# Cross attention with 8-wide heads: head groups of 5, 5 and 6 in place of four groups of 4, and probabilities packed in 10 runs of 128 keys

### What is the reference?

```python
q = x @ Wq                      # (.., 128) as 16 heads of 8
k = context @ Wk                # 77 keys
v = context @ Wv
scores = einsum('bhqd,bhkd->bhqk', q, k) * 8 ** -0.5    # layer 3: masked
weights = softmax(scores, axis=-1)
out = einsum('bhqk,bhkd->bhqd', weights, v)
y = out.reshape(.., 128) @ Wo
# around it, the residual and the layer norm: x = layernorm(x + y)
```

### Which lines change?

The 16 heads are split into groups of 5, 5 and 6. The probabilities of a tile's 16 heads lie in one buffer of 1232 keys, padded to 1280, and are transposed in 10 runs of 128; a group turns 3, 3 and 4 of them, and a head may be split between two runs. The values of a run are placed in a 128x128 matrix with zeros in the columns of the heads that the run doesn't hold, and ten pairs of matmuls add up in one bank over all 128 columns. In layer 0 they are issued one run at a step. The placing takes one matmul pair for each head of each run, and the copy of a lane's output moves from step 2 to step 5.

```diff
@@ -743,22 +743,23 @@
     T = nt * P
-    HG = 4
-    SC = HG * CTX
-    GROUPS = H // HG
+    FIRST = (0, 5, 10, H)
+    GROUPS = len(FIRST) - 1
+    RUNS = -(-H * CTX // P)
+    RUN = tuple(a * CTX // P for a in FIRST[:-1]) + (RUNS,)
+    heads_of = [FIRST[g + 1] - FIRST[g] for g in range(GROUPS)]
+    runs_of = [RUN[g + 1] - RUN[g] for g in range(GROUPS)]
+    in_run = [[h for h in range(H) if h * CTX < (b + 1) * P and (h + 1) * CTX > b * P] for b in range(RUNS)]
     LC = len(L) * CTX
-    RUNS = -(-SC // P)
-    WIDE = HG * DH
-
-    BEFORE = HG * CTX - CTX
-    AFTER = RUNS * P
-
-    R = 7
+    AROUND = P
+    PLACES = 4
+
+    R = PER
     EVERY = 3
-    S = k.signals("kT_ps kT kblock kblock_pool v_ps v mover zeros placed_ps placed padded qT_ps qT mask scores max less exp sums inv norm pT_ps pT wv_ps outT y "
+    S = k.signals("kT_ps kT kblock kblock_pool v_ps v mover zeros no_values placed_ps placed padded qT_ps qT mask scores max less exp sums inv norm pT_ps pT wv_ps outT y "
@@ -776,13 +777,18 @@
         return u + 1 - (u + 1) // EVERY
+    def free(u):
+
+        before = u - PER
+        return before + 1 if unit(u)[1] == GROUPS - 1 else before + nt + 1
+
         return j - 1 if rest == 0 and 1 <= j <= len(L) else None
-    Y_AT, YT_AT, TURN_Y_AT, STEPS_AT, TURN_X_AT, X_AT = 7, 8, 9, (10, 11, 12, 13, 15), 17, 18
+    OUT_AT, Y_AT, YT_AT, TURN_Y_AT, STEPS_AT, TURN_X_AT, X_AT = 5, 7, 8, 9, (10, 11, 12, 13, 15), 17, 18
@@ -792,24 +798,30 @@
         V = k.tmp("values", [CTX, len(L), D])
-        mover = k.tmp("mover", [CTX, BEFORE + CTX + AFTER])
-
-        VA = k.tmp("placed_values", [P, RUNS, GROUPS, len(L), WIDE])
+        mover = k.tmp("mover", [CTX, AROUND + CTX + AROUND])
+
+        VA = k.tmp("placed_values", [P, RUNS, len(L), D])
         qT = [k.tmp(f"qT{j}", [P, T]) for j in L]
-        nmax = k.tmp("nmax", [P, R, HG]); sums = k.tmp("sums", [P, R, HG]); inv = k.tmp("inv", [P, R, HG])
-
-        pT = k.group["L2w1"][:, 0:2 * RUNS * T].rearrange("p (g b n) -> p g b n", g=2, b=RUNS)
-        outT = k.group["L2w2"][:, 0:2 * T].rearrange("p (g n) -> p g n", g=2)
-        runs = k.group["L2w2"][:, 2 * T:2 * T + R * RUNS * P].rearrange("p (r n) -> p r n", r=R)
-        prob = runs[:, :, 0:SC].rearrange("p r (h n) -> p r h n", h=HG)
+        small = [k.tmp(name, [P, R, max(heads_of)]) for name in ("nmax", "sums", "inv")]
+        nmax, sums, inv = ([t[:, u, 0:heads_of[u // nt]] for u in range(R)] for t in small)
+
+        pT = k.group["L2w1"][:, 0:2 * max(runs_of) * T].rearrange("p (g b n) -> p g b n", g=2, b=max(runs_of))
+        outT = k.tmp("outT", [P, 2, T])
         yT = k.tmp("yT", [P, T])
+        runs = k.tmp("prob", [P, nt, RUNS * P])
+        prob = [runs[:, u % nt, FIRST[u // nt] * CTX:FIRST[u // nt + 1] * CTX].rearrange("p (h n) -> p h n", n=CTX) for u in range(R)]
         if mask is not None:
-            mrow = k.tmp("mask_rows", [P, HG, CTX], BF16)
+            mrow = k.tmp("mask_rows", [P, max(heads_of), CTX], BF16)
         end = LaneEnd(k, S, st, io, y=y_bank, xT=y_bank)
+        def scored(u):
+
+            n = heads_of[unit(u)[1]]
+            return bank(u % 4)[:, 0:n * CTX].rearrange("p (h n) -> p h n", n=CTX)
+
         def placing(b):
-            return bank(6 + b % 2)[:, 0:GROUPS * len(L) * WIDE].rearrange("p (g j n) -> p g j n", g=GROUPS, j=len(L))
+            return bank(6 + b % 2)[:, 0:PLACES * len(L) * DH].rearrange("p (i j d) -> p i j d", i=PLACES, j=len(L))
@@ -845,21 +857,20 @@
                             pe.wait_ge(S["less"], others(before))
-                    ins = pe.matmul(bank(u % 4)[:, 0:SC], qT[j][:, t * P:(t + 1) * P],
-                                    kblock[j][:, HG * hg:HG * hg + HG, :].rearrange("p h n -> p (h n)"),
+                    ins = pe.matmul(scored(u), qT[j][:, t * P:(t + 1) * P], kblock[j][:, FIRST[hg]:FIRST[hg + 1], :],
                     if mask is not None:
-                        ins = pe.matmul(bank(u % 4)[:, 0:SC], k.one16[:, :], mrow[0:1, :, :].rearrange("p h n -> p (h n)"),
-                                        start=False, stop=True)
+                        ins = pe.matmul(scored(u), k.one16[:, :], mrow[0:1, 0:heads_of[hg], :], start=False, stop=True)
                         pe.wait_ge(S["pT"], u - 1)
-                    for b in range(RUNS):
-                        ins = pe.transpose(bank(4 + u % 2)[:, b * P:(b + 1) * P], runs[:, u % R, b * P:(b + 1) * P],
-                                           w["ident"])
+                    j, hg, t = unit(u)
+                    for b in range(runs_of[hg]):
+                        at = (RUN[hg] + b) * P
+                        ins = pe.transpose(bank(4 + u % 2)[:, b * P:(b + 1) * P], runs[:, t, at:at + P], w["ident"])
@@ -867,27 +878,25 @@
                         pe.wait_ge(S["placed"], b - 1)
-                    out = placing(b).rearrange("p g j (h d) -> p h g j d", h=HG)
-                    values = V[:, :, :].rearrange("p j (g h d) -> p h g j d", g=GROUPS, h=HG)
-                    for h in range(HG):
-                        at = BEFORE + b * P - h * CTX
-                        ins = pe.matmul(out[:, h], mover[:, at:at + P], values[:, h], start=True, stop=True)
+                    for i, h in enumerate(in_run[b]):
+                        at = AROUND + b * P - h * CTX
+                        ins = pe.matmul(placing(b)[:, i], mover[:, at:at + P], V[:, :, h * DH:(h + 1) * DH], start=True, stop=True)
                     ins.then_inc(S["placed_ps"], 1)
-                def weigh(g):
+                def weigh(g, b):
                     j, hg = divmod(g, GROUPS)
-                    pe.wait_ge(S["pT"], nt * (g + 1))
-                    if g == 0:
+                    if b == 0:
+                        pe.wait_ge(S["pT"], nt * (g + 1))
+                    if g == 0 and b == 0:
                         pe.wait_ge(S["placed"], RUNS)
-                    if hg == 0 and j >= 1:
+                    if hg == 0 and b == 0 and j >= 1:
                         pe.wait_ge(S["outT"], j)
-                    for b in range(RUNS):
-                        rows = min(P, SC - b * P)
-                        ins = pe.matmul(bank(6)[WIDE * hg:WIDE * hg + WIDE, 0:T], VA[0:rows, b, hg, j, :],
-                                        pT[0:rows, g % 2, b, :], start=(b == 0), stop=(b == RUNS - 1))
-                    ins.then_inc(S["wv_ps"], 1)
+                    i = RUN[hg] + b
+                    rows = min(P, H * CTX - i * P)
+                    pe.matmul(bank(6)[:, 0:T], VA[0:rows, i, j, :], pT[0:rows, g % 2, b, :],
+                              start=(i == 0), stop=(i == RUNS - 1)).then_inc(S["wv_ps"], 1)
@@ -904,11 +913,13 @@
                         scores(s + 6)
-                    if 0 <= s + 4 < RUNS:
-                        place(s + 4)
-                    g, rest = divmod(s - nt - 1, nt)
-                    if rest == 0 and 0 <= g < G:
-                        weigh(g)
+                    if s in (-4, -3):
+                        for b in range(RUNS * (s + 4) // 2, RUNS * (s + 5) // 2):
+                            place(b)
+                    g, b = divmod(s - nt - 1, nt)
+                    if 0 <= g < G:
+                        for i in range(b, runs_of[g % GROUPS], nt):
+                            weigh(g, i)
@@ -928,33 +939,39 @@
                         if u >= R:
-                            act.wait_ge(S["pT_ps"], u - R + 1)
+                            act.wait_ge(S["pT_ps"], free(u))
                             act.wait_ge(S["max"], u + 1)
-                            for h in range(HG):
-                                ins = act.activation(prob[:, u % R, h, :], bank(u % 4)[:, h * CTX:(h + 1) * CTX], ACT.Exp,
-                                                     bias=nmax[:, u % R, h:h + 1], accum_out=sums[:, u % R, h:h + 1])
+                            for h in range(heads_of[unit(u)[1]]):
+                                ins = act.activation(prob[u % R][:, h, :], bank(u % 4)[:, h * CTX:(h + 1) * CTX], ACT.Exp,
+                                                     bias=nmax[u % R][:, h:h + 1], accum_out=sums[u % R][:, h:h + 1])
                             act.wait_ge(S["less"], others(u))
-                            act.activation(prob[:, u % R, :, :], prob[:, u % R, :, :], ACT.Exp).then_inc(S["exp"], 1)
-                    if 0 <= s + 2 < RUNS:
-                        act.wait_ge(S["placed_ps"], s + 3)
-                        act.activation(VA[:, s + 2, :, :, :], placing(s + 2), ACT.Copy).then_inc(S["placed"], 1)
+                            act.activation(prob[u % R], prob[u % R], ACT.Exp).then_inc(S["exp"], 1)
+                    if s == -3:
+                        act.wait_ge(S["no_values"], 1)
+                    if s in (-3, -2):
+                        for b in range(RUNS * (s + 3) // 2, RUNS * (s + 4) // 2):
+                            act.wait_ge(S["placed_ps"], b + 1)
+                            n, h = len(in_run[b]), in_run[b][0]
```

(34 more changed lines are left out.)

### What did one profiled run look like?

One profiled execution on the slowest core, in us unless ns is written; L12 is line 12 of the kernel. 1 busy time (PEld: TensorE's weight loads), 2 busy tenths in 40 slices (PEclk: granted clock), 3 DMA queues, 4 the chain that ended last, 5 costly groups with the idle time before them and its releaser, 6 DMA issues. The chain is left out here.

```text
span 1018.8 us, 11405 instructions; the slowest of 8 cores (1013.0 to 1018.8 us)
## 1 busy us (share of the span) xinstructions
PE 773.7 (76%) x3714; PEld 486.4 (48%) x3716; DVE 577.0 (57%) x1639; ACT 356.4 (35%) x933; POOL 282.2 (28%) x320
## 2 busy tenths in 40 slices
PE   3679999698759589993995106479779999689792
PEld 2454444386638545543793004348633333346451
DVE  1866666356698877755504994654443322375334
ACT  2247666353321267760231103144311111134331
POOL 2354434211275244530902652300000000121020
PEclk9679999899779889995996656779959999879775
DMA  9100000000000060000003000000000000000000
GB/s 231 41 0 1 1 1 1 0 1 1 1 0 1 1 217 0 1 1 1 1 1 124 41 0 1 0 1 1 1 1 0 1 0 0 1 1 2 2 1 5
DMA packets 6686, 17.45 MB, mean 17 GB/s; under 512 B 1924, under 2 KB 5124, under 8 KB 5732
## 3 DMA queue, kind: packets, MB, share of 16 engines
q1 hardware_dynamic: 6628, 16.73, 5.5%
HBM read 16.60 MB, written 0.13 MB: 16 GB/s over the span
## 5 line engine op out<-in xcount | busy, mean ns | idle before, releaser
L293 POOL TENSOR_TENSOR stats<-stats,minus_half 128x4 f32<-128x4 f32 (+2 forms) x47 | 45.3, 979 | 427.1 <-DVE stats L267 351.4
L1033 POOL TENSOR_TENSOR in_L2w<-in_L2w,inv 128x308 f32<-128x308 f32 x72 | 50.3, 699 | 82.6 <-DVE inv L1005 80.1
L2580 DVE TENSOR_SCALAR hT<-psum,in_vec 128x512 f32<-128x512 f32 x32 | 24.0, 751 | 82.3 <-PE psum L2494 82.3
L2494 PE MATMUL psum<-xm,in_L2w 128*128 128x512 f32 x128 | 64.6, 640 | 0.4 <-DVE xm L2570 0.4
L2505 PE MATMUL psum<-hT,in_L2w 128*128 128x512 f32 x128 | 58.7, 603 | 0.0
L996 DVE TENSOR_REDUCE nmax<-psum 128x4 f32<-128x308 f32 x72 | 34.0, 472 | 42.6 <-PE psum L848 29.3
L848 PE MATMUL psum<-kblock,qT 128*128 128x308 f32 x144 | 54.8, 467 | 4.1 <-ACT in_L2w L935 1.6
L2534 ACT ACTIVATE hT<-psum,in_vec 128x512 f32<-128x512 f32 x32 | 22.0, 687 | 96.6 <-PE psum L2494 96.6
L1708 POOL TENSOR_TENSOR prob<-prob,inv 128x385 f32<-128x385 f32 (+1 forms) x48 | 41.9, 872 | 45.2 <-DVE inv L1688 45.1
L888 PE MATMUL psum<-in_L2w,placed_values 128*32 128x512 f32 (+3 forms) x120 | 52.3, 557 | 0.6 <-ACT in_L2w L951 0.6
L951 ACT ACTIVATE in_L2w<-psum 128x384 f32<-128x384 f32 x72 | 35.7, 500 | 38.4 <-PE psum L861 38.2
(11 more groups left out here) (511 smaller groups left out, 1946.0 us busy)
## 6 DMA issues: line engine op xcount, KB each, us to landing
in_L2w<-in_L2w_dram SPq DMA_DIRECT2D x2, 2048.0 KB, 12.9
in_L1wi<-in_L1wi_dram SPq DMA_DIRECT2D x1, 2048.0 KB, 9.8
in_L1wo<-in_L1wo_dram SPq DMA_DIRECT2D x1, 2048.0 KB, 16.2
in_L<-in_L_dram SPq DMA_DIRECT2D x1, 1988.0 KB, 10.9
in_L<-in_L_dram SPq DMA_DIRECT2D x1, 1280.0 KB, 20.4
in_L<-in_L_dram SPq DMA_DIRECT2D x1, 1028.0 KB, 13.3
X<-in_x_dram SPq DMA_DIRECT2D x4, 256.0 KB, 5.1
in_rows<-in_rows_dram SPq DMA_DIRECT2D x1, 644.0 KB, 7.9
```

The costliest lines, as they stand in the source:

```text
L293: pool.tensor_tensor(st[j][0:n_rows, 0:tiles, 9], st[j][0:n_rows, 0:tiles, 8], k.half[0:n_rows, 0:tiles], ALU.pow).then_inc(S["ln_rs"], 1)
L1033: pool.tensor_tensor(prob[:, u % R, :, :], prob[:, u % R, :, :], rep(inv[:, u % R, :], 2, CTX), ALU.mult).then_inc(S["norm"], 1)
L2494: pe.matmul(ps[j][:, 1 + f % 2, :], W1[:, e, f * P:(f + 1) * P], xm[j][:, :], start=True, stop=True).then_inc(S["h_ps"], 1)
```

### How fast was the old version?

| | |
|---|---|
| median of 3 runs | 1020.64 us (1020.38 to 1022.21) |
| profiled execution | 1020.88 us, span 1018.8 us on core 4 |
| busy, of the span | TensorE 76%, its weight loads 48%, VectorE 57%, ScalarE 35%, GpSimd 28% |
| first call, layer 0 | about 60 to 197 us |
| second call, layer 3 | about 960 to 997 us |
| TensorE's clock, 960 to 982 us | 0.50 granted |
| TensorE's clock, 985 to 988 us | 1.00 granted |

### Did it help?

The edit cost 0.94% of the run time.

| | before | after |
|---|---|---|
| median | 1021.42 us (4 runs, 1020.38 to 1036.40) | 1030.24 us (4 runs, 1029.66 to 1032.91) |
| ratio | | 1.0094 (95% interval 1.0081 to 1.0106) |
| first call, layer 0 | 136.7 us | 139.6 us |
| ... up to the first turn | 14.2 | 28.5 |
| ... from there to its end | 122.5 | 111.1 |

The change makes the kernel 0.9% slower. Some executions of a kernel run over 1.5% longer as a whole, like the one of 1036.40 us, and the ratio leaves them out. The stage lengths are means of the eight cores of the profiled execution; the first call is taken from GpSimd's zeroing of the mover to TensorE's first product of the next stage, the second from the same zeroing to GpSimd's first zeroing of the next stage. The first turn is the first transpose of probabilities. The two calls account for 2.9 + 5.5 = 8.4 us.

What follows compares the result with a forecast made beforehand. TensorE was taken to set the time: the first call gains 14.5 - 4.5 - 2 = 8 us and the second loses 1 us net, giving 1013.5 us, between 1008 and 1020.

Steps and rivals of the forecast that it cites:

- TensorE sets the time: First call, four lanes: TensorE busy 96%, so fewer weighting matmuls and transposes gain 3.6 us a lane, 14.5 us.
- the 52-row pieces: Weighting, first call: late weight loads add 0.25 us to six matmuls, four times a lane; 0.9 us a lane back.
- The second call loses 1 us net: Second call: placing costs 6 us more at half clock, about half covered; weighting and transposes return 2 us.
- Placing costs the first call 3.6 us and 1 us of waiting: First call's start: 26 more matmuls at 0.14 us each, plus about 1 us waiting for many small copies.
- The output copy at the lane's end: First call: the copy shares the step where the next lane overwrites its bank; about 0.7 us three times.
- The way to the other side: Slower, chance 0.12: lane-end stalls of several us, split weighting eats the gain, second call stays at half clock; about 1024 us.
- The split weighting: Weighting split at ten places a lane instead of four, each with an exposed load of 0.25 us, eating the gain.

### Why was the prediction wrong?

It forecast 1013.5 us, 7 us faster; the kernel took 1030.24 us, 9 us slower. The main cause of the outcome is the set-up at the start of the two calls, where nothing can be turned yet: the first turn of the first call came 14.3 us later (28.5 us after the start, not 14.2), and the second call as a whole took 43.2 us, not 37.7. Against these 19.8 us stand 11.4 us of gain.

Two more kernels split the 14.3 us. With the copy into the mover made by ScalarE and the runs weighed in bursts, the first turn came 20.6 us after the start; with 10 pairs of placing matmuls besides, instead of 25, it came after 16.7. So 7.9 us go with the mover's copy (the wait, and the half clock that came with it), 3.9 with the 15 further pairs, and 2.5 us remain, which no run splits. Point by point:

- **TensorE sets the time, so fewer columns are time gained (14.5 us in the first call).** Right in kind, and too low. With the mover copied by ScalarE, the output copy early and the runs in bursts, the first call from its first turn on took 102.8 us instead of 122.5, 19.7 us less. TensorE's waits for ScalarE's copies and exponentials, which the sum left out, fell from 3.8 to 1.4 us there; the rest of the difference was not traced. Six weighting matmuls took 2.81 us before and take 2.58 in bursts of the change, so the 0.23 us counted for the 52-row pieces was there. But not every short piece costs it: the change's last run has 80 rows, and its weight load came 0.24 us after the one ahead, like any other.
- **The second call loses 1 us net, about half of the placing being covered as the clock rises at its own time.** Wrong: it lost 5.5 us. The clock didn't rise at its own time: with 25 pairs of placing matmuls it was still 0.50 some 32 us after the start, against 22 before. The first turn came 8.7 us later, and 3.2 us were regained behind it (2 were forecast). With 10 pairs the call took 36.9 us, and with the old kernel's 12 pairs issued twice 43.2 us. Nothing was covered.
- **Placing costs the first call 3.6 us and 1 us of waiting.** Too low, but not by much in itself: with the mover's wait taken away the first turn came 6.4 us later than before. The price was that of full clock. In the changed kernel as it was, scores and placing ran at half clock, and there 15 pairs less made the first call 5.4 us shorter.
- **The mover's copy isn't in the sum at all.** This is the largest miss. The change puts 4.37 us of zeroing ahead of GpSimd's three products of the keys. VectorE's 77x77 copy then took 7.49 us instead of 1.64, TensorE waited 4.88 us, and its clock fell. With this copy made by ScalarE alone the first call was 7.9 us shorter. The Trainium skill, "SBUF — State Buffer", section "Who interferes with whom", says that a VectorE copy in a 2-port mode and GpSimd exclude one another for a whole instruction, whoever issues first. By that rule the copy, begun during the zeroing, would pay the 0.8 us that were left of it, or one product of 2.25 us more; the trace agrees that it waits for GpSimd, but it waited for all three products, 6.68 us, and ended 0.05 us behind the last.
- **The output copy at the lane's end costs 0.7 us three times.** The right place, a third of the size: 2.33 us three times. Ahead of the output copy in its step ScalarE does six exponentials one by one, 1.80 us, and a copy. A dip of the clock follows; in all, taking the waits away with the bursts gave 7.9 us.
- **The way to the other side named the lane ends, the split weighting and a second call at half clock throughout (1024 us).** Two of three came true: the lane ends, and the half clock, for 32 of the call's 43 us if not to its end. The split weighting is not one of them: in the changed kernel a pair of weighting matmuls takes 0.86 us to the next turn, 97.26 to 98.12, 0.43 each, with no load exposed:

```profile
97.26 1.02 PE L898 MATMUL psum<-in_L2w,placed_values 128*128 128x512 f32 x2
...
98.12 0.49 PE L873 MATMUL psum<-in_const,prob 128*128 128x128 f32 x3
```

With the mover's copy and the lane ends mended and all of the placing kept, the kernel took 0.991 (0.9883 to 0.9937) of the time of before. That is close to the 0.993 that was forecast for the unmended one, and by chance: its first call gained 13.3 us where 8 were forecast, and its second lost 4.8 where 1 was. The idea that fewer columns pay was right; what stands at the edges of the pipeline was priced too low, or not at all. How much of the 7.9 us of the mover's copy is idle time and how much is the lower clock was not separated.

### What carries over to other kernels?

A change that makes the steady part of a pipeline cheaper often pays with set-up work, and that work stands where nothing hides it: price it at the clock which the rows show at a stage's start (here half for the first 22 us of a call of 38), and count instructions rather than columns, since each small matmul cost the same (0.22 us at half clock for 8 columns as for 32). Follow every new instruction in the queue of an engine that shares something with another, even where that queue had slack: with 4.4 us of zeroing new on GpSimd, a copy on VectorE grew from 1.64 to 7.49 us, and taking that copy off VectorE gave back 7.9 us. And when a copy is moved to a later step, list all that its engine does ahead of it in that step.

### What did the runs show of the hardware?

- A small VectorE copy (77x77, 0.18 us where GpSimd is idle) took 7.49 us (8.09 on one core) when it began during GpSimd's zeroing, and got in between none of the three products behind it. Before, begun during the first product, it took 1.64 us and ended 0.05 us after that product.
- TensorE's granted clock fell from 1.00 to 0.50 while the engine had no gap: with the mover's copy and the lane ends mended it was busy 6.00 of 6 us at a mean of 0.56, in the midst of 25 pairs of placing matmuls of 32 columns, and so on all eight cores. With 10 such pairs it stayed at 1.00 on six cores. With 24 pairs of 128 columns in the old kernel's first call it stayed at 1.00 on all eight. In the second call 25 pairs of 8 columns went with a rise 10 us later than 12 pairs of 32. Which of these differences the clock goes by was not tried.
- At half clock a placing matmul took 0.22 us both with 32 moving columns (old kernel) and with 8 (changed kernel); its weights had 128 columns each time. The Trainium skill, "TensorE: Matmul & The Clock Gate", section "LDWEIGHTS (loading the stationary operand)", says that a load's time goes by its columns and not by its rows. The loads of weighting agree in direction: at full clock 0.19 us for 128 columns, with 80 rows as with 128, and 0.11 us for the old kernel's 32 columns.
